# Two layers on 8 cores: expert blocks taken from two halves of the list, routing in pieces, attention matrices loaded beside the expert blocks

**Profiler page.** One profiled execution on the slowest core, in us unless ns is written; L12 is line 12 of the kernel. 1 busy time (PEld: TensorE's weight loads), 2 busy tenths in 40 slices (PEclk: granted clock), 3 DMA queues, 4 the chain that ended last, 5 costly groups with the idle time before them and its releaser, 6 DMA issues.

```text
span 3169.7 us, 35780 instructions; the slowest of 8 cores (3085.3 to 3169.7 us)
## 1 busy us (share of the span) xinstructions
PE 2188.3 (69%) x11570; PEld 1089.7 (34%) x11570; DVE 1113.2 (35%) x1946; ACT 843.1 (27%) x1285; POOL 576.1 (18%) x777
## 2 busy tenths in 40 slices
PE   2575887777709999577677668043858769585787
PEld 2353555454504444233333334011313223122343
DVE  0043444444403222132233224134644544223666
ACT  0132333333201111021112112001224456393222
POOL 1221222211100100122222212122221121000122
PEclk9797888887759999798888889576978889798899
DMA  8827998895192222768776871722031120602111
GB/s 150 157 48 93 134 133 114 120 121 80 47 165 82 98 107 100 255 191 279 266 236 218 274 248 54 166 81 87 21 114 47 48 93 1 133 1 101 53 54 53
DMA packets 100884, 382.03 MB, mean 121 GB/s; under 512 B 32370, under 2 KB 49522, under 8 KB 88178
## 3 DMA queue, kind: packets, MB, share of 16 engines
q0 software_dynamic: 34000, 237.04, 34.7%
q1 hardware_dynamic: 66706, 142.72, 14.6%
HBM read 575.56 MB, written 131.33 MB: 223 GB/s over the span
## 4 chain that ended last, share of the span: by engine, by line
PE 48%; DMA 20%; DVE 11%; issue 7%; ACT 4%; another core or an unknown queue 4%; POOL 3%; SPq 1%; POOLq 1%; DVEq 0%; ACTq 0%
DMA m_bias<-b,m_bidx 8%; PE psm L1162 6%; PE psm L555 4%; DMA a_yb<-ys,slot 4%; PE psx L1162 4%; PE psm L1131 3%; PE psm L1123 3%; PE psx L1143 3%; PE psx L1636 3%; DMA d_xf<-xin 3%; PE psr L1598 3%; PE psm L679 2%; PE psm L1621 2%; DMA x<-a_ya 2%
## 5 line engine op out<-in xcount | busy, mean ns | idle before, releaser
L1674 ACT ACTIVATE a_p<-psm,a_negb 128x1024 bf16<-128x1024 f32 (+1 forms) x320 | 299.9, 986 | 286.4 <-PE psm L1621 284.0
L1162 PE MATMUL psm<-m_w,m_xT 128*128 128x512 bf16 x1248 | 277.9, 380 | 6.2 <-DMA m_w<-w3b,m_widx 4.8
L1636 PE MATMUL psx<-a_p,a_v 128*65 128x512 bf16 (+3 forms) x640 | 185.9, 374 | 97.5 <-DVE a_p L1759 52.6
L1162 PE MATMUL psx<-m_w,m_hT 128*128 128x512 bf16 x624 | 157.8, 411 | 36.5 <-ACT m_hT L1229 36.5
L1162 PEld LDWEIGHTS psm<-m_w,m_xT 128*128 128x128 bf16 x1248 | 121.9, 98 | 155.8 <-issue 10.7
L1225 ACT ACTIVATE m_h<-m_hb 128x512 bf16<-128x512 f32 x78 | 48.6, 630 | 441.9 <-DVE m_hb L1338 440.5
L1338 DVE TENSOR_TENSOR m_hb<-psm,m_bias 128x512 f32<-128x512 f32 x78 | 52.5, 689 | 237.3 <-DMA m_bias<-b,m_bidx 206.8
L1621 PE MATMUL psm<-a_qt,a_kt 64*128 64x512 bf16 (+3 forms) x640 | 120.3, 371 | 20.6 <-ACT a_p L1674 17.7
L782 ACT CAST d_PT<-psm 128x512 bf16<-128x512 f32 x96 | 57.0, 594 | 270.4 <-PE psm L589 270.4
L1131 PE MATMUL psm<-xb,m_w 128*128 128x512 bf16 x512 | 123.2, 384 | 4.8 <-DVE m_zh L1313 4.8
L1143 PE MATMUL psx<-m_w,m_zh 128*128 128x512 bf16 x512 | 113.2, 383 | 16.8 <-DVE m_xz L1327 12.5
(11 more groups left out here) (264 smaller groups left out, 3976.3 us busy)
## 6 DMA issues: line engine op xcount, KB each, us to landing
ys<-m_yt SPq DMA_DIRECT2D x39, 512.0 KB
w1b<-w1T POOLq DMA_DIRECT2D x8, 2048.0 KB, 29.8
w3b<-w3T POOLq DMA_DIRECT2D x8, 2048.0 KB, 30.4
w2b<-w2T POOLq DMA_DIRECT2D x8, 2048.0 KB, 30.1
xs<-c_zero SPq DMA_DIRECT2D x39, 256.0 KB, 23.0
m_xg<-xs SPq DMA_DIRECT2D x39, 256.0 KB
d_xf<-xin SPq DMA_DIRECT2D x16, 512.0 KB, 5.4
d_xtk<-xtok SPq DMA_DIRECT2D x16, 512.0 KB, 4.6
```

Of the source, the lines that this page charges most:

```text
L1162: i = t.matmul(bank[half][:], xT[:, d, :], w[:, d * D + half * 512:d * D + half * 512 + 512], start=d == 0, stop=d == ND - 1)
L1636: i = t.matmul(k.psx[hi][0:65, c0:512], q.V65[kb][:, h * 65:h * 65 + 65], q.P[s % 4][:, hi, c0:512], start=kb == 0, stop=kb == 4 * qc + 3)
L1674: i = s.activation(q.P[n % 4][:, :, c0:512], k.sp[n % 2][:, :, c0:512], AF.Exp, bias=q.negb[qc % 2][:, hp:hp + 1], scale=0.125)
```

**Old kernel.**

| | us |
|---|---|
| median of 3 runs | 3172.25 (3156.31 to 3315.94) |
| profiled execution, its own time | 3171.41 |
| its span on the slowest core (core 2) | 3169.7 |
| spans of the other cores | 3085.3 to 3160.1 |

**Task.**

```python
x = layernorm(x + delta_rule_attention(x))            # stage 1, L0 attention
# stage 2: 8 experts, each token goes to the best 2
scores = softmax(x @ gate_w.T); top_vals, idx = top_k(scores, 2)
for e in range(8):                                    # xs = x * weight
    h  = silu(xs @ w1[e].T + b1[e])
    y += ((h @ w2[e].T + b2[e]) * (xs @ w3[e].T + b3[e])) * (idx == e)
z = silu(x @ sw1.T) * (x @ sw2.T) @ sw3.T             # shared expert, 2048 wide
x = layernorm(x + y + z)
x = layernorm(x + causal_attention(x))                # stage 3, 16 heads of 64
x = layernorm(x + token_shift_ffn(x))                 # stage 4
```

**Patch.** Blocks: step b no longer takes block b but, for even b, block b/2, and for odd b, block 20 + b/2; a gather is skipped where the block before it in the list has the same expert. The bias gather is issued before the one of w2. Routing: VectorE's slot computation is cut into pieces, one behind each of the first shared products; the two counting matmuls come after the second up product; three of the six shared matrices are loaded near the end of stage 1, the other three behind the constants. The scatters come one tile in three products, from the eighth on; the loads of x for them are ordered by that. Attention: three of its four matrices are loaded in 12 pieces of 512 KB beside steps 18 to 29 of the blocks; the expert rows and `zx` of the first four tiles are gathered at once, into buffers of their own (those of the keys and others not yet in use).

```diff
@@ allocate
-    q.wq = f.wv = SB("a_wq", [128, ND * D], BF16)
     c.push()
-    q.wo = SB("a_wo", [128, ND * D], BF16)
...
+    q.wo = SB("a_wo", [128, ND * D], BF16)
+    q.wq = f.wv = SB("a_wq", [128, ND * D], BF16)
+    q.ye = [[q.KT[2 * t + i][:].bitcast(F32) for i in range(2)] for t in range(4)]
+    q.ze = [q.zx, q.r[0], q.r[1], q.yb]
@@ l0a_pool
+        if i == 12:
+            c.sig("l0_q_full").wait_ge(g, 3, 7)
+            load_shared(c, k, g, "sw1T", 0)
+        if i == NT - 2:
+            c.sig("l0_k_full").wait_ge(g, NT - 1, 1)
+            load_shared(c, k, g, "sw2T", 0)
+            c.sig("l0_v_full").wait_ge(g, NT - 1, 1)
+            load_shared(c, k, g, "sw1T", 1)
@@
+def block(b):
+    return b // 2 if b % 2 == 0 else HALF + b // 2      # HALF = 20
@@ scatter_tile
-    return g * 4 + n // 4 if n % 4 == 2 else None
+    t, off = divmod(g * 16 + n - 8, 3)
+    return t if off == 0 and 0 <= t < NT else None
@@ l0f_sp (shared part)
-            if t > 4 * g:
-                store_z(c, k, y, t - 1)
-        store_z(c, k, y, 4 * g + 3)
...
+        if n == 15:
+            for t in range(4 * g, 4 * g + 4):
+                store_z(c, k, y, t)
+                if 1 <= t < NT - 1:
+                    load_xz(t + 1)
@@ l0f_pool
-    for n, (buf, nm, ih) in enumerate(((m.w1[0], "sw1T", 0), ... six of them)):
-        c.sig(f"ld_{nm}{ih}").then_inc(g.dma_start(out=buf[:], ...), 0, by=16)
+    c.sig("ld_mix").wait_ge(g, "all")
+    for nm, ih in (("sw2T", 1), ("sw3T", 0), ("sw3T", 1)):
+        load_shared(c, k, g, nm, ih)
...
         gather_w(c, k, g, "w3", b + 2)
+        gather_bias(c, k, g, b + 2)
         gather_w(c, k, g, "w2", b + 2)
-        gather_bias(c, k, g, b + 2)
+        if 16 <= b < 28:
+            load_attention(c, k, g, b - 16)
@@ gather_w (gather_bias, load_rows and the store of ys alike)
-    ... bass.IndirectOffsetOnAxis(ap=m.widx[:, b:b + 1], axis=0)
+    ... bass.IndirectOffsetOnAxis(ap=m.widx[:, block(b):block(b) + 1], axis=0)
@@
+def load_attention(c, k, g, n):
+    slot, nm = ((k.q.wk, "akT"), (k.q.wv, "avT"), (k.q.wq, "aqT"))[n // 4]
+    cols = slice(n % 4 * 2 * D, (n % 4 + 1) * 2 * D)
+    c.sig("ld_" + nm).then_inc(g.dma_start(out=slot[:, cols], in_=c.inp[nm][:, cols]), n % 4, by=16)
@@ l0f_pe: the counting matmuls
+            if s == 1:
+                count_rows()
@@ route_dve (five yields in all; run by l0f_dve)
-    done(v.tensor_tensor(m.same[:, 2:NB], m.eb[:, 2:NB], m.eb[:, 0:NB - 2], ALU.is_equal), "same")
-    done(v.memset(m.same[:, 0:2], 0.0), "same0")
+    done(v.tensor_tensor(m.same[:, 1:NB], m.eb[:, 1:NB], m.eb[:, 0:NB - 1], ALU.is_equal), "same")
+    for first in (0, HALF):
+        done(v.memset(m.same[:, first:first + 1], 0.0), ("first", first))
@@ l0f_dve
-    route_dve(c, k, v)
+    route = route_dve(c, k, v)
+    next(route)
...
+        if g == 0 and n >= 1:
+            next(route, None)
@@ l1a_sp
+    for t in range(4):
+        c.sig(f"ld_ze{t}").then_inc(y.dma_start(out=q.ze[t][:], in_=k.zx[t * 128:(t + 1) * 128, :]), 0, by=16)
@@ l1a_pool
-    gather_y(0)
-    for slot, nm in ((q.wk, "akT"), (q.wv, "avT"), (q.wq, "aqT"), (q.wo, "aoT")):
-        c.sig("ld_" + nm).then_inc(g.dma_start(out=slot[:], in_=c.inp[nm]), 0, by=16)
+    for t in range(4):
+        for i, sl in enumerate((k.s1, k.s2)):
+            ins = g.indirect_dma_start(q.ye[t][i], None, k.ys, bass.IndirectOffsetOnAxis(ap=sl[:, t:t + 1], axis=0), ...)
+            c.sig(f"ld_ye{t}").then_inc(ins, i, by=16)
+    c.sig("ld_aoT").then_inc(g.dma_start(out=q.wo[:], in_=c.inp["aoT"]), 0, by=16)
```

More of the change, by code:

```diff
@@ L22 @@
 NB = 39
+HALF = (NB + 1) // 2
 class Signal:
@@ L1000, in l0f_sp, with load_xa, load_xz @@
     c.sig("st_x11").wait_ge(y, NT - 1)
[L1001 to L1010, removed]
-            if t > 4 * g:
-                store_z(c, k, y, t - 1)
-        store_z(c, k, y, 4 * g + 3)
+    def load_xa(t):
+        if t >= 2:
+            c.sig("m_xs1").wait_ge(y, t - 2)
+            c.sig("m_xs2").wait_ge(y, t - 2)
+        c.sig(f"ld_xa{t % 2}").then_inc(y.dma_start(out=m.xa[t % 2][:], in_=k.x1[t * 128:(t + 1) * 128, :]), t, by=16)
+    def load_xz(t):
+        if t >= 2:
+            c.sig(f"st_z{t % 2}").wait_ge(y, t - 2)
+        c.sig(f"ld_xz{t % 2}").then_inc(y.dma_start(out=m.xz[t % 2][:], in_=k.x1[t * 128:(t + 1) * 128, :]), t, by=16)
+    for t in range(2):
+        load_xa(t)
+        load_xz(t)
+    for g, n in shared_order():
+        t = scatter_tile(g, n)
+        if t is not None and t + 2 < NT:
+            load_xa(t + 2)
+        if n == 15:
[3 more added lines that the diff above has]
+                    load_xz(t + 1)
     c.sig("st_z0").wait_ge(y, NT - 2)
@@ L1023, in l0f_sp @@
         c.sig("m_y").wait_ge(y, b, 1)
-        i = y.dma_start(out=k.ys[b * 128:(b + 1) * 128, :], in_=m.yt[b % 2][:])
+        i = y.dma_start(out=k.ys[block(b) * 128:(block(b) + 1) * 128, :], in_=m.yt[b % 2][:])
         c.sig(f"st_y{b % 2}").then_inc(i, b, by=16)
@@ L1039, in load_rows, with load_shared @@
         c.sig("m_tx").wait_ge(y, b - 3)
-    c.sig(f"ld_xg{b % 3}").then_inc(y.dma_start(out=k.m.xg[b % 3][:], in_=k.xs[b * 128:(b + 1) * 128, :]), b, by=16)
+    c.sig(f"ld_xg{b % 3}").then_inc(y.dma_start(out=k.m.xg[b % 3][:], in_=k.xs[block(b) * 128:(block(b) + 1) * 128, :]), b, by=16)
+def load_shared(c, k, g, nm, ih):
+    m = k.m
+    buf = {"sw1T": (m.w1[0], m.w3[0]), "sw2T": (m.w1[1], m.w3[1]), "sw3T": (m.w2[0], m.w2[1])}[nm][ih]
+    c.sig(f"ld_{nm}{ih}").then_inc(g.dma_start(out=buf[:], in_=c.inp[nm][ih * 128:(ih + 1) * 128, :]), 0, by=16)
 def l0f_pool(c, k, g):
@@ L1045, in l0f_pool @@
     m.lim_slot, m.lim_w, m.lim_b = g.to_reg(NB * 128 - 1), g.to_reg(NE * 128 - 1), g.to_reg(NE - 1)
-    for n, (buf, nm, ih) in enumerate(((m.w1[0], "sw1T", 0), (m.w1[1], "sw2T", 0), (m.w3[0], "sw1T", 1),
-                                       (m.w3[1], "sw2T", 1), (m.w2[0], "sw3T", 0), (m.w2[1], "sw3T", 1))):
-        c.sig(f"ld_{nm}{ih}").then_inc(g.dma_start(out=buf[:], in_=c.inp[nm][ih * 128:(ih + 1) * 128, :]), 0, by=16)
+    c.sig("ld_mix").wait_ge(g, "all")
+    for nm, ih in (("sw2T", 1), ("sw3T", 0), ("sw3T", 1)):
+        load_shared(c, k, g, nm, ih)
     for gr, n in shared_order():
@@ L1091, in gather_w @@
         c.sig("m_up").wait_ge(g, 3, 15)
-    i = g.indirect_dma_start(buf[:], None, src, bass.IndirectOffsetOnAxis(ap=m.widx[:, b:b + 1], axis=0),
+    i = g.indirect_dma_start(buf[:], None, src, bass.IndirectOffsetOnAxis(ap=m.widx[:, block(b):block(b) + 1], axis=0),
                              bounds_check=m.lim_w, oob_is_err=False)
     c.sig(f"ld_{wname}_{b % 2}").then_inc(i, b, by=16)
+def load_attention(c, k, g, n):
+    slot, nm = ((k.q.wk, "akT"), (k.q.wv, "avT"), (k.q.wq, "aqT"))[n // 4]
+    cols = slice(n % 4 * 2 * D, (n % 4 + 1) * 2 * D)
+    c.sig("ld_" + nm).then_inc(g.dma_start(out=slot[:, cols], in_=c.inp[nm][:, cols]), n % 4, by=16)
 def gather_bias(c, k, g, b):
@@ L1100, in gather_bias @@
         c.sig("m_y").wait_ge(g, b - 2, 1)
-    i = g.indirect_dma_start(m.bias[b % 2][:], None, c.inp["b123"], bass.IndirectOffsetOnAxis(ap=m.bidx[:, b:b + 1], axis=0),
+    i = g.indirect_dma_start(m.bias[b % 2][:], None, c.inp["b123"], bass.IndirectOffsetOnAxis(ap=m.bidx[:, block(b):block(b) + 1], axis=0),
                              bounds_check=m.lim_b, oob_is_err=False)
@@ L1107, in l0f_pe, with count_rows @@
     m = k.m
[L1108 to L1111, removed]
+    def count_rows():
+        c.sig("ld_mix").wait_ge(t, "all")
+        c.sig("m_oh").wait_ge(t, 0)
+        t.matmul(k.psr[:, 0:128], m.su01[:], m.ohb[:], start=True, stop=True)
+        c.sig("m_cnt").then_inc(t.matmul(k.psr[:, 128:256], m.one128[:], m.ohb[:], start=True, stop=True), 0)
     for g in range(4):
@@ L1266, in route_dve @@
     c.sig("m_oh").then_inc(v.tensor_tensor(m.ohb[:], m.oh1[:], m.oh2[:], ALU.add), 0)
+    yield
     c.sig("m_cnt").wait_ge(v, 0)
@@ L1272, in route_dve @@
         done(i, ("pre", t))
+        if t % 8 == 7:
+            yield
     tot = m.pre[:, 128:136]
@@ L1466, in l1a_sp @@
     c.sig("ld_acon").then_inc(y.dma_start(out=q.one1[:], in_=c.inp["c_one1_bf"]), "all", by=16)
-    c.sig("ld_zx0").then_inc(y.dma_start(out=q.zx[:], in_=k.zx[0:128, :]), 0, by=16)
     for ev in plan():
-        if ev[0] == "comb" and ev[1] + 1 < NT:
+        if ev[0] == "comb" and 4 <= ev[1] + 1 < NT:
             t = ev[1] + 1
@@ L1515, in gather_y @@
             c.sig(f"st_x2{t % 2}").wait_ge(g, t - 2)
-        if t >= 1:
-            c.sig("a_c1").wait_ge(g, t - 1)
+        c.sig("a_c2" if t == 4 else "a_c1").wait_ge(g, t - 1)
         for nm, dst, sl in ((f"ld_ya{t % 2}", q.ya[t % 2], k.s1), ("ld_yb", q.yb, k.s2)):
@@ L1529, in rstd @@
         c.sig(done).then_inc(i, t)
-    gather_y(0)
-    for slot, nm in ((q.wk, "akT"), (q.wv, "avT"), (q.wq, "aqT"), (q.wo, "aoT")):
-        c.sig("ld_" + nm).then_inc(g.dma_start(out=slot[:], in_=c.inp[nm]), 0, by=16)
+    for t in range(4):
```

(30 more changed lines are left out.)

**After the run.** Faster: a run takes 7.7% less time than it did.

The kernel after takes 2921.93 us (median of 4 runs, 2916.66 to 2924.65), against 3172.25 before. The ratio is 0.923 with a 95% interval of 0.919 to 0.928. The forecast was 2927, 2870 to 2990.

A forecast was written before the change was run, and what follows sets the result against it. The prediction took TensorE's waits for transfers in three places to bound the kernel, each counting in full. Its terms sum as 3172 - 70 - 120 - 60 + 5 = 2927 us, range 2870 to 2990.

The forecast's parts named there:

- start of the shared part: Start of the shared part: router's constants sit behind 12 MB of shared matrices; putting them ahead of the loads removes 70 us.
- expert blocks: Expert blocks: 162 us of stalls, mostly bias waits; a change of expert costs one buffer set, not two; 120 us removed.
- start of the second attention: Second attention's start: rows wait behind 8 MB of matrices, then tile after tile; fetching four tiles' rows at once removes 60 us.
- The rival: From a follow-up, not the forecast: expert blocks' queue order was the stall; stage below 580 us, time down 50 or more.
- collision term: Expert blocks, slowest core: one stall of 22 us stays where both halves change expert within a step or two.
- small waits: Expert blocks, slowest core: 20 us of waits stay, part of them from the 12 attention pieces.
- strongest counter-case: Expert blocks: TensorE without pauses is granted less clock, 200 us more; with some collisions about 3180 us; no separate chance given.
- end of the shared part: End of the shared part: one more load of x beside the first 8 MB of gathers costs about 5 us.

**Why the prediction was right, and where its reasons were not.**

The time was forecast at 2927 us and came out at 2921.93. The four terms, forecast, then measured in the mean of the 8 cores, then between the slowest core before (core 2) and the slowest after (core 3), for which the forecast was made: start of the shared part -70, -65 and -70; its end +5, +3 and +3; expert blocks -120, -113 and -122; start of the second attention -60, -55 and -56. Every term has the right sign and is within 7 us. That the total came within 5 us is partly luck: which core is the slowest, and how far one run's stage lies from the next run's, move it by as much.

**The main cause is that a change of expert reloads one set of buffers instead of two.** With the blocks taken from the two halves of the list and nothing else changed, the kernel took 3059.2 us and the expert blocks 523.7 us (630.4 before); with everything else of the change in place and the blocks back in the list's order they took 635.4 us. The bytes agree with the count in the forecast: seven changes of expert no longer load 6 MiB of matrices and 1.5 MiB of biases a second time, 7 x 7.86 MB = 55.0 MB, and the queue that carries them moved 237.04 MB before and 182.01 MB after. The rival, that the bias stood behind the matrices in the queue, is refuted: the bias issued ahead of w2, alone, left the kernel at 3166.1 us, against 3173.0 for the kernel before measured beside it.

**The collision term was right too.** A collision is two changes of expert in neighbouring steps, each loading its own set. The forecast left 22 us for two changes of expert in neighbouring steps on the slowest core and 20 us for small waits. From the ends of VectorE's last product of each block, against the 12.49 us of a plain block (the sum is over all steps):

| core after | steps over by 0.4 us or more (excess, us) | sum of excess |
|---|---|---|
| 0 | 8: 4.1, 23: 5.7, 26: 1.5 | 11.3 |
| 2 | 7: 3.2, 15: 2.7, 23: 11.7, 26: 3.0 | 21.1 |
| 3 (slowest) | 8: 4.9, 16: 5.6, 23: 8.2, 24: 17.3 | 36.0 |
| 5 | 7: 5.4, 10: 5.8, 18: 13.0, 25: 0.4, 26: 15.2, 36: 2.1 | 42.1 |

On core 3 the pair costs 25.5 us and all other steps 10.5, against the 22 and 20 of the forecast. In core 3 steps 23 and 24 are both a change of expert, in core 5 steps 17 and 18 and again 25 and 26, as the stalls of the kernel before place them in the list. Five cores have such pairs and a mean excess of 33.2 us, the three without 19.3. Before, the excess was 125 to 159, with 22 to 25 us at each change on core 2. A pair after still costs 13 to 25 us, so the gain needs both: one set less to load at each change, and changes that don't fall into neighbouring steps. The attention pieces loaded beside the blocks are part of the small waits: with them moved away the stage was 7.8 us shorter.

**The clock went the other way than the forecast's strongest counter-case.** That case was that TensorE, with fewer pauses, would be granted less. The windows of the expert blocks of core 2 (us, then busy time and count of PE, PEld, DVE, ACT, POOL, then clock, DMA share, GB/s), before:

```profile
1338.00:1986.00 648.00, 477.56 (x2488) 231.09 (x2488) 210.11 (x311) 122.85 (x156) 146.62 (x148) 0.89 0.67 220
```

and after:

```profile
1277.00:1788.00 511.00, 453.84 (x2488) 220.59 (x2488) 214.06 (x311) 123.24 (x156) 153.91 (x160) 0.98 0.58 184
```

The same 2488 matmuls are 24 us shorter, since the first matmuls behind a pause run slower: the 16 products of w2 behind a pause of 2.6 us, at a change of expert in the kernel after, took 5.30 us, elsewhere 3.61. Before, behind pauses of 10.6 and 8.9 us, they took 4.16 and 4.55, and the 8 transposes ahead of them 1.01 instead of 0.61. 0.89 and 0.98 are means of the two levels, 1.2 and 2.4 GHz; at 0.98 nearly the whole stretch was at the higher one. About a sixth of this core's 137 us is clock given back, inside the stalls that the forecast counted by block lengths.

**The start of the shared part: right number, incomplete reason.** The forecast said that the router's constants stood behind 12 MB of matrices and that putting them ahead brings 70 us. That step failed in its size: it gave no time to the matrices themselves, and the three early loads, which the change has and the forecast doesn't mention, made up for it. That the term came out is luck in this respect. Constants first, and nothing else, brought 40 us at the third up product and 28 at the first down product: the matrices take about 12 us each and TensorE needs two of them for its first pair of products. The other 27 us come from loading three matrices in the idle DMA time at the end of stage 1; without these early loads, all else changed, the third up product came 45.3 us after stage 1 and not 18.2. Routing in pieces and scattering from the eighth product on is worth the 12 us between the two kernels without early loads: the first down product comes 105.4 us after stage 1 with the constants first and nothing else, and 93.3 us after it with everything changed but the early loads. How the constants were held shows in the transfers of core 2 before (KB each, us to landing):

```profile
m_bval<-c_bval SPq DMA_DIRECT2D x1, 156.0 KB, 13.1
m_rev<-c_rev SPq DMA_DIRECT2D x1, 64.0 KB, 1.8
m_j<-c_j SPq DMA_DIRECT2D x1, 64.0 KB, 1.9
m_su<-c_su SPq DMA_DIRECT2D x1, 32.0 KB, 37.7
m_one<-c_one SPq DMA_DIRECT2D x1, 32.0 KB, 49.0
m_id_bf<-c_id_bf SPq DMA_DIRECT2D x1, 32.0 KB, 60.4
m_pcol<-c_pcol SPq DMA_DIRECT2D x1, 0.5 KB, 25.3
```

and after:

```profile
m_su<-c_su SPq DMA_DIRECT2D x1, 32.0 KB, 3.9
m_one<-c_one SPq DMA_DIRECT2D x1, 32.0 KB, 3.6
m_id_bf<-c_id_bf SPq DMA_DIRECT2D x1, 32.0 KB, 3.8
```

They are issued in the order `m_rev`, `m_j`, `m_bval`, `m_pcol`, `m_su`, `m_one`, `m_id_bf`, 0.4 to 0.8 us apart. They didn't wait for all 12 MB: from the third on, each landed about 12 us after the one before it, the time of one 2 MB matrix. The Trainium skill's page "DMA: Bandwidth & Descriptors", section "Queues, rings and completion order", says that a DMA engine goes in turns round the queues that have work, and takes a whole packet of descriptors at each turn. This trace agrees, if a matrix's share on an engine is one such packet: one small transfer per matrix.

**The second attention: right.** The forecast named rows waiting behind 8 MB of matrices, then tile after tile. With four tiles' rows fetched at once and the three matrices still loaded in this stage, but behind the rows, 41 of the 54.5 us remained; taking the 6 MB out of the stage is worth the other 13, and costs about 8 in the expert blocks. Of the 13, 12 are the two stores of normalised tiles that stand on the chain of waits: 21.4 us with the matrices beside them, 9.2 with these moved away, in the mean of the cores.

**The end of the shared part: right.** One more load of x between the last down products: third up product to first expert product +3.2 us, with one wait of 21.1 us on core 2's chain for a tile of x beside the first expert gathers, where before a store of `zx` of 13.6 us and a load of x of 10.8 us stood.

Open: the bias order's own worth. On the blocks in the list's order it shows nothing. With the halves it probably counts: the kernel with everything changed but the attention matrices, which it loads late, has the same expert blocks as the halves alone but for this order, and they took 509.2 us against 523.7, shorter on each of the 8 cores, by 7 to 20 us. The kernel after and the one without early loads, whose expert blocks are the same, differ by 1.8 us (517.0 and 518.8), but the unchanged blocks of before differed by 10 between two runs (630.4 and 640.9). Each is a single profiled run, so about 15 us for the order, of which the attention pieces take 8 back, is likely and not shown.

**What to carry to other kernels.**

Where sorted work alternates between two buffers, let each buffer walk its own stretch of the sorted list: a change of weights then costs one load, and the loads of the two buffers fall apart in time, except where changes of the two stretches meet in neighbouring steps. Before sizing a stall at a stage's start, follow two chains, the small transfers that stand beside a bulk load and the bulk load itself; removing one only uncovers the other. In a stage whose rows pass through two buffers, order the small row transfers ahead of the matrices first, and only then ask whether the matrices have to leave the stage.

**What the runs showed of the hardware.**

- A 32 KB transfer on SyncE's queue needed up to 60.4 us beside six 2 MB loads issued by GpSimd, and 3.8 us without them. A queue of its own protected a small transfer little: of seven, the first two landed after 1.8 and 1.9 us, and from the third on one landed per 2 MB load.
- Two 512 KB stores on SyncE's queue, one after the other on the chain of waits, took 21.4 us together with 8 MB of loads issued ahead of them, and 9.2 us with only 2 MB of loads issued in that stretch (means of the cores).
- TensorE's mean granted clock over the expert blocks was 0.89 with seven stalls of 22 to 25 us and 0.98 with small ones: the denser run was granted more, and 2488 matmuls took 453.8 us instead of 477.6.
- Stage 1, the same in all eight kernels but for three loads at its end in three of them, ended at 874.9 to 888.2 us as the mean of the cores over eight kernels, and on single cores between 855.6 and 920.3. Differences under 10 us in a span are read by stretch here, or not at all.
